# Six of sixteen copies of transposed probabilities on DVE in the last two slots, and earlier in its queue

## The chip, the cores and the metric

The kernel runs on the 8 NeuronCores of one Trainium2 chip, with the same program and different data on each core. A core has five engines with a queue each: PE (TensorE, matrix products and transposes), ACT (ScalarE), DVE (VectorE), POOL (GpSimd) and SP (SyncE, which here issues the transfers). The engines wait for each other by semaphores. The metric is device microseconds of the slowest core.

## The reference, cut to what matters

A decoder of two layers on 8 sequences of 256 tokens with 128 features. The stretch of time that the change touches is the cross attention of layer 0: 16 heads of 8 features, with a bias from a matrix of distances, and a softmax over 256 keys.

```python
def reference(x, ctx_1024, fside_BxSxS2_0, ...):      # x (8, 256, 128); 16 heads of 8
    # layer 0: gated recurrence, cross attention (below), mixture of 8 experts
    # layer 1: linear attention, mLSTM, mixture of 8 experts
...
        scores = jnp.einsum('bhqd,bhkd->bhqk', q, k)
        distance_bias = -jnp.log(distances + 1e-09) * jnp.abs(distance_scaling)
        scores = scores + distance_bias[:, None, :, :]
        attn = jax.nn.softmax(scores, axis=-1)
        out = jnp.einsum('bhqk,bhkd->bhqd', attn, v)
        out = out.transpose(0, 2, 1, 3).reshape(b, sq, e)
        return out @ Wo.T + bo
```

## The kernel before

**Slots and units.** Each core finishes its own sequence, but the routing of layer 0's experts has a capacity over all sequences, so each core computes attention for all eight: eight *slots*, its own first. A slot is cut into 16 *units* (UNITS): a unit is one half of the 256 queries and two heads. So there are 128 units, numbered through; slot 6 has 96 to 111 and slot 7 has 112 to 127. Everything is float32 but the scores' operands.

**A unit's way through the engines.** PE computes scores(n) into one of two banks (line 1057, bank SCORE + n % 2). DVE adds the distance bias and takes the row minimum (line 1598, two instructions per unit, from the bank to `mix` and `mneg`; each is followed by a short read of the accumulator). I call it bias(n). ACT takes the exponential (line 801, two per unit, tile `prob`): exp(n). PE transposes the four 128x128 blocks (line 1076) into one of two banks TURN + n % 2: turn(n). The turned block of 128x512 goes from PSUM to SBUF, into tile `pT` with six buffers: copy(n), by ACT (line 788) or by DVE (line 1581). PE weighs the values with it, four units at a time, 32 small products (line 1098): weigh(o) for units 4o to 4o+3.

**Who waits for whom.** scores(n) wait for bias(n-2), because of the two banks (line 1054). bias(n) waits for scores(n) and for exp(n-4) (lines 1589 to 1591). exp(n) waits for bias(n) and turn(n-4). turn(n) waits for exp(n) and copy(n-2) (`wait_copied`, line 1061). copy(n) waits for turn(n) and for the weighing that frees its buffer. weigh(o) waits for its four copies.

**The order in each queue.** Each engine's instructions come from generators, one for each kind of work (recurrence, projections, attention, outcome of a slot, experts). A generator yields a key ahead of each step, and `together` always takes the generator with the least key. Keys count slots; `unit_at` gives a unit's key, and I write keys in units here. Within one generator the order is that of its code, whatever its keys are. The attention generators give these orders for step n:

- PE: scores(n+2), then the weighing of units n-7 to n-4 if n-4 is 3 modulo 4, then turn(n-2).
- ACT: exp(n), and at n+0.58 copy(n-3) if it is ACT's (`copied_by_act`).
- DVE: bias(n), and at key n+1.02 copy(n-3) if it is DVE's, then bias(n+1). So the copy of unit n has the key n+4.02 and stands between bias(n+3) and bias(n+4).

ACT_COPIES gives ACT the copies 2 to 15 of each slot's 16; DVE has 0 and 1. After the last unit a second loop makes the copies that are left (line 1603 on DVE, keys n+0.49).

**What else runs in the last two slots.** The experts 4 to 7 of layer 0: PE's up products (line 1180, two per expert), ACT's tanh (line 837), DVE's product with it (line 1729, `hid`, two per expert), PE's down product (line 1161), ACT's copy of the result (line 842). In DVE's queue the products of line 1729 have the keys 105.9 and 108.8 (expert 4), 111.04 and 113.28 (expert 5), 115.84 and 118.08 (expert 6), 120.64 and 122.88 (expert 7). PE's second up product of an expert waits for DVE's first product, and the down product for the second. The outcome of the slot before (lines 1131, 817, 1635 to 1664) is also done there. The end of slot 7's projections lies in the beginning of slot 6: DVE's second cast of the keys and queries (line 1574, key 99.68) releases a subtraction on POOL (line 645), after which SP sends `qk_p` to DRAM and loads it back, spread, into `qr` and `kr` for slot 7 (`bounce_qk`, line 494); scores(112) are the first that need it. SP's queue issues layer 1's expert weights behind that.

Of the kernel before, what the change touches and what calls it, by code (L numbers as in the profile page):

```python
# [37 lines left out]
UNITS = NT * (H // 2)  # L38
ALL_UNITS = SLOTS * UNITS
# [22 lines left out]
TURN_LAG, COPY_LAG, WEIGH_LAG = 2, 3, 4  # L62

ACT_COPIES = (2, 3, 4, 5, 6, 7, 8, 9, 10, 11, 12, 13, 14, 15)


HV = HD + 1
# [18 lines left out]
    return int(np.prod(shape))  # L86


def copied_by_act(unit):
    return unit % UNITS in ACT_COPIES  # L90


def together(*lanes):
# [25 lines left out]
def decoder(nc, a, out):  # L119
    with ExitStack() as ctx:  # L120
# [3 lines left out]
        def sig(name, per):  # L124
            return Signal(nc, ctx, name, per)
# [214 lines left out]
        p_turned = sig("p_turned", UNITS)  # L340
        pT_dve = sig("pT_dve", UNITS - len(ACT_COPIES))
        pT_act = sig("pT_act", len(ACT_COPIES))
        pv_done = sig("pv_done", OCTETS)
# [71 lines left out]
        def unit_at(unit):  # L415
            return unit / UNITS
# [497 lines left out]
        def _(pe):  # L914
            def tok(n):
                return slice(n * P, (n + 1) * P)

            def half(n):
                return slice(n * S, (n + 1) * S)
# [119 lines left out]
            def attention():  # L1039
                def scores(unit):  # L1040
                    k, u = divmod(unit, UNITS)
                    qt, hp = divmod(u, H // 2)
                    if unit == 0:
                        pe.wait_ge(half_in[0], 32 * PARTS)
                    elif unit == H // 4:
                        pe.wait_ge(half_in[1], 32 * PARTS)
                    elif unit == UNITS:
                        pe.wait_ge(half_in[0], 64 * PARTS)
                    elif unit == UNITS + H // 4:
                        pe.wait_ge(half_in[1], 64 * PARTS)  # L1050
                    elif u == 0:
                        pe.wait_ge(qr_in.sem, qr_in.at(k - 2, qr_in.per))
                    if unit >= 2:
                        pe.wait_ge(s_biased.sem, unit - 1)
                    for j in range(2):
                        h = 2 * hp + j
                        last = nc.tensor.matmul(bank[SCORE + unit % 2][:, half(j)], qr[:, k % 2, h, tok(qt)], kr[:, k % 2, h, :],  # L1057
                                                start=True, stop=True)
                    last.then_inc(s_psum.sem, 1)

                def wait_copied(unit):

                    k, u = divmod(unit, UNITS)
                    by_act = sum(copied_by_act(n) for n in range(u + 1))
                    if copied_by_act(unit):
                        pe.wait_ge(pT_act.sem, pT_act.at(k, by_act))
                    else:
                        pe.wait_ge(pT_dve.sem, pT_dve.at(k, u + 1 - by_act))

                def turn_probs(unit):  # L1070
                    pe.wait_ge(p_ready.sem, unit + 1)
                    if unit >= 2:
                        wait_copied(unit - 2)
                    for j in range(2):
                        for kt in range(NT):
                            last = nc.tensor.transpose(bank[TURN + unit % 2][:, tok(NT * j + kt)], prob[:, unit % PROB_RING, j, tok(kt)], ident[:])  # L1076
                    last.then_inc(p_turned.sem, 1)

                def weigh(octet):

                    k, q = divmod(octet, OCTETS)
                    qt, t = divmod(q, H // 8)
                    if q == 0:
                        pe.wait_ge(v_ready.sem, v_ready.at(k, 1))
                        if k >= 1:

                            pe.wait_ge(value_ready.sem, k)
                    for n in range(4):
                        wait_copied(4 * octet + n)
                    for kt in range(NT):  # L1090
                        for h in range(8 * t, 8 * t + 8):
                            r, g, m = SPOT[h]
                            unit, j = 4 * octet + (h % 8) // 2, h % 2
                            first = kt == 0 and h == FIRST_IN_GROUP[g]
                            left = (h + 1) * GROUP - m * HV
                            window = v_pad[:, k % V_RING, kt].rearrange("p h c -> p (h c)")[:, left:left + GROUP]
                            to = r * S + qt * P
                            last = nc.tensor.matmul(bank[VALUE][g * GROUP:(g + 1) * GROUP, to:to + P], window,  # L1098
                                                    pT[:, unit % PT_RING, tok(NT * j + kt)], start=first, stop=kt == NT - 1,
                                                    tile_position=(0, g * GROUP), skip_group_check=True)  # L1100
                    last.then_inc(pv_done.sem, 1)

                yield unit_at(-1)
                scores(0)
                scores(1)
                for unit in range(ALL_UNITS + WEIGH_LAG):
                    yield unit_at(unit)
                    if unit + 2 < ALL_UNITS:
                        scores(unit + 2)
                    yield unit_at(unit + 0.38)  # L1110
                    if WEIGH_LAG < unit and (unit - WEIGH_LAG) % 4 == 3:
                        weigh((unit - WEIGH_LAG) // 4)
                    yield unit_at(unit + 0.19)
                    if TURN_LAG <= unit < ALL_UNITS + TURN_LAG:
                        turn_probs(unit - TURN_LAG)
# [255 lines left out]
        def _(dve):  # L1371
# [16 lines left out]
            def alone():  # L1388
                dve.sem_inc(passed_dve, 1)
# [186 lines left out]
            def attention():  # L1576
                def turned_copy(unit):
                    dve.wait_ge(p_turned.sem, unit + 1)
                    if unit >= PT_RING:
                        dve.wait_ge(pv_done.sem, (unit - PT_RING) // 4 + 1)  # L1580
                    nc.vector.tensor_copy(pT[:, unit % PT_RING], bank[TURN + unit % 2][:]).then_inc(pT_dve.sem, 1)

                for unit in range(ALL_UNITS):
                    yield unit_at(unit)
                    k, u = divmod(unit, UNITS)
                    qt, hp = divmod(u, H // 2)
                    if u == 0:
                        dve.wait_ge(bias_ready.sem, k + 1)
                    dve.wait_ge(s_psum.sem, unit + 1)
                    if unit >= SC_RING:  # L1590
                        dve.wait_ge(p_ready.sem, unit - SC_RING + 1)
                    alone()
                    for j in range(2):
                        if j == 1:
                            yield unit_at(unit + 0.10)
                            alone()
                        col = qt * H + 2 * hp + j
                        last = nc.vector.tensor_tensor_reduce(sc[:, unit % SC_RING, j], bank[SCORE + unit % 2][:, j * S:(j + 1) * S],  # L1598
                                                              nb[:, k, qt], 1.0, BIG, ALU.add, ALU.min, mneg[:, k % 2, col:col + 1])
                    last.then_inc(s_biased.sem, 1)  # L1600
                    yield unit_at(unit + 1.02)
                    if unit >= COPY_LAG and not copied_by_act(unit - COPY_LAG):
                        turned_copy(unit - COPY_LAG)
                for unit in range(ALL_UNITS, ALL_UNITS + COPY_LAG):
                    yield unit_at(unit + 0.49)
                    if not copied_by_act(unit - COPY_LAG):
                        turned_copy(unit - COPY_LAG)
# [252 lines left out]
            def second_moe():  # L1860
# [13 lines left out]
                for e in range(NE):  # L1874
# [5 lines left out]
                    dve.wait_ge(expert_added.sem, e + 1)  # L1880

            course(opening, rnn, proj, attention, outcome, own_route, first_moe, combine, middle, tail, second_moe)


# [99 lines left out]
```

## Time and profile before

| | us |
|---|---|
| median of 3 runs | 347.52 |
| lowest and highest run | 341.99, 348.0 |
| profiled execution | 340.43 |
| its span on the slowest core (core 7) | 338.7 |
| spans of the 8 cores | 332.5 to 338.7 |
| busy on core 7: PE, ACT, DVE, POOL | 303.1, 243.6, 232.6, 69.5 |

The profile is that of core 7. The span is from its first to its last instruction; 340.43 - 338.7 = 1.7 us lie around it. Times are counted from the start of the span. Busy PE is not PE at its peak, since matrix products are pipelined and their ends are modelled. In the rows below an instruction's line is its line in the kernel, and `[0.94 <-PE ...]` says for how long the engine had been idle and what ended that. Several equal instructions in a row are put together (x4). A row of the windows has the stretch, its length, the busy us of PE, PE's weight loads, DVE, ACT and POOL (each with its count of instructions), the granted clock of PE as a share of 2.4 GHz, the busy share of the DMA engines and GB/s. Slots 6 and 7 lie between about 196 and 253 us.

### The profile page before, as it was taken

Reading aid. Unit: us, or ns where it says so; the run is one execution under the profiler, and the core shown is the slowest. Engines: PE = TensorE matmul, PEld = TensorE weight load, DVE = VectorE, ACT = ScalarE, POOL = GpSimd, SP = SyncE. Lnnn points to the kernel's source line nnn. Section 1 sums busy time; section 2 is a strip of 40 time slices with the busy share of each in tenths; the row PEclk is TensorE's granted clock in tenths of the full one; section 3 lists DMA queues with packets and bytes.
Section 4 is the critical chain, followed back from the end, with each engine's and each line's share of the span. In section 5 each row is a group of like instructions: output and inputs, shape, how many; then the busy total and the mean of one; then the engine's idle time right before and its main releaser. Section 6 shows DMA issues by size and latency. Waiting matters only on the chain.

```text
span 338.7 us, 8409 instructions; the slowest of 8 cores (332.5 to 338.7 us)
## 1 busy us (share of the span) xinstructions
PE 303.1 (90%) x2821; PEld 251.2 (74%) x2821; DVE 232.6 (69%) x973; ACT 243.6 (72%) x560; POOL 69.5 (21%) x95
## 2 busy tenths in 40 slices
PE   1887778999899999999999989999978998979996
PEld 1676557777778887878888867789857785857995
DVE  3567767689979979989969968667528584542112
ACT  1784696999899999989989989888862321314541
POOL 4133232052241250250250140000000230220000
PEclk9999997999999999999999999999999999987999
DMA  7745159439248128416015115931120000000000
GB/s 188 242 136 138 32 137 276 134 105 198 60 120 208 33 66 184 114 56 149 3 46 135 26 38 140 273 95 37 63 63 2 0 0 2 0 0 2 2 2 15
DMA packets 27003, 29.83 MB, mean 88 GB/s; under 512 B 2984, under 2 KB 21808, under 8 KB 25968
## 3 DMA queue, kind: packets, MB, share of 16 engines
q1 hardware_dynamic: 26960, 29.29, 32.6%
q8 instruction: 23, 0.38, 0.5%
q14 instruction: 20, 0.16, 0.2%
HBM read 24.95 MB, written 4.33 MB: 86 GB/s over the span
## 4 chain that ended last, share of the span: by engine, by line
PE 65%; DVE 10%; ACT 7%; issue 7%; DMA 6%; SPq 2%; POOL 2%; DVEq 0%; POOLq 0%; ACTq 0%
PE bank L1076 12%; PE bank L1161 8%; PE bank L1098 8%; PE bank L1057 6%; PE bank L1347 5%; PE bank L938 4%; PE bank L1180 4%; DMA kr<-bounce_k 3%; ACT prob L801 2%; PE bank L947 2%; ACT pT L788 2%; PE bank L930 2%; PE bank L1131 2%; DMA rnn_pack<-in_rnn_pack 2%; PE bank L925 1%
## 5 line engine op out<-in xcount | busy, mean ns | idle before, releaser
L801 ACT ACTIVATE prob<-mix,mneg 128x256 f32<-128x256 f32 x256 | 120.3, 511 | 10.1 <-DVE mneg L1598 10.0
L1598 DVE CUSTOM_DVE_ANT_0 mix<-bank,nb 128x256 f32<-128x256 f32 x256 | 97.1, 418 | 20.6 <-PE bank L1057 19.0
L1076 PE MATMUL bank<-rnn_pack,prob 128*128 128x128 f32 x512 | 79.0, 277 | 3.9 <-ACT pT L788 3.7
L1076 PEld LDWEIGHTS bank<-rnn_pack,prob 128*128 128x128 f32 x512 | 58.4, 141 | 14.7 <-issue 6.4
L788 ACT COPY pT<-bank 128x512 f32<-128x512 f32 x112 | 64.9, 580 | 6.2 <-PE bank L1076 6.2
L1057 PE MATMUL bank<-kr,qr 72*128 72x256 bf16 x256 | 49.4, 274 | 6.2 <-DVE mneg L1598 3.5
L1098 PE MATMUL bank<-pT,v_pad 128*32 128x128 f32 x1024 | 35.2, 279 | 3.4 <-ACT pT L788 3.1
L1098 PEld LDWEIGHTS bank<-pT,v_pad 128*32 128x32 f32 x1024 | 26.9, 111 | 12.0 <-ACT pT L788 7.0
L1057 PEld LDWEIGHTS bank<-kr,qr 72*128 72x128 bf16 x256 | 23.4, 99 | 15.5 <-DVE mneg L1598 6.9
L1161 PE MATMUL bank<-w_down,hid 128*128 128x128 f32 x256 | 31.1, 275 | 0.0
L1161 PEld LDWEIGHTS bank<-w_down,hid 128*128 128x128 f32 x256 | 30.2, 192 | 0.4
L925 PE MATMUL bank<-idle_zeros 128*128 128x256 f32 x120 | 28.8, 385 | 1.0 <-ACT y_exp L848 1.0
L938 PE MATMUL bank<-n_rnn_xnT,rnn_pack 128*128 128x256 f32 x96 | 28.6, 411 | 1.1 <-ACT n_rnn_xnT L717 1.1
L925 PEld LDWEIGHTS bank<-idle_zeros 128*128 128x128 f32 x120 | 21.9, 190 | 4.2 <-ACT y_exp L848 1.1
L907 ACT ACTIVATE hid<-bank,later_pack 128x256 f32<-128x256 f32 x32 | 13.4, 471 | 14.5 <-PE bank L1347 14.3
L725 ACT ACTIVATE mix<-bank,b_rnn_half 128x256 f32<-128x256 f32 x48 | 20.8, 476 | 3.3 <-PE bank L938 3.3
L1598 DVE DVE_READ_ACCUMULATOR2_ANT mneg<- 128x1 f32 x256 | 21.2, 83 | 0.0
L938 PEld LDWEIGHTS bank<-n_rnn_xnT,rnn_pack 128*128 128x128 f32 x96 | 17.3, 206 | 3.8 <-ACT n_rnn_xnT L717 1.7
L1877 DVE SCALAR_TENSOR_TENSOR x_e<-bank,gate,x_e 128x128 f32<-128x128 f32 x16 | 4.9, 346 | 20.2 <-PE bank L1161 20.2
L1347 PE MATMUL bank<-n_moe_xnT,w_up 128*128 128x256 f32 x64 | 18.0, 435 | 0.0
L642 POOL TENSOR_TENSOR mix<-mix,qk_p 128x512 f32<-128x512 f32 x7 | 8.1, 1160 | 45.0 <-DVE qk_p L1571 45.0
L1180 PE MATMUL bank<-n_moe_xnT,w_up 128*128 128x256 f32 x64 | 16.6, 381 | 0.6 <-DVE hid L1729 0.6
(269 smaller groups left out, 433.4 us busy)
## 6 DMA issues: line engine op xcount, KB each, us to landing
w_up<-in_w_up SPq DMA_DIRECT2D x8, 512.0 KB, 7.3
w_down<-in_w_down SPq DMA_DIRECT2D x8, 512.0 KB, 8.5
qr<-bounce_q SPq DMA_DIRECT2D x18, 192.0 KB
kr<-bounce_k SPq DMA_DIRECT2D x18, 192.0 KB
nb<-in_dist SPq DMA_DIRECT2D x8, 256.0 KB, 5.0
bounce_k<-qk_p SPq DMA_DIRECT2D x8, 192.0 KB, 2.5
bounce_q<-qk_p SPq DMA_DIRECT2D x7, 192.0 KB, 2.2
kr<-bounce_k SPq DMA_DIRECT2D x12, 96.0 KB
```

The costliest lines, as they stand in the source:

```text
L725: ins = nc.scalar.activation(dst[:, e], gate_bank(k, g)[:, e * S:(e + 1) * S], ACT.Tanh, bias=b_rnn_half[:, g * EH + e:g * EH + e + 1], sc ...
L788: nc.scalar.copy(pT[:, unit % PT_RING], bank[TURN + unit % 2][:]).then_inc(pT_act.sem, 1)
L801: last = nc.scalar.activation(prob[:, unit % PROB_RING, j], sc[:, unit % SC_RING, j], ACT.Exp, scale=-1.0, bias=mneg[:, k % 2, col:col + 1])
L925: nc.tensor.matmul(bank[idle][:, 0:S], idle_zeros[:, 0:P], idle_zeros[:], start=True, stop=True)
L938: ins = nc.tensor.matmul(gate_bank(k, g)[:, half(e)], w_rnn[:, c * P:(c + 1) * P], n_rnn.xnT[:], start=True, stop=True)
L1057: last = nc.tensor.matmul(bank[SCORE + unit % 2][:, half(j)], qr[:, k % 2, h, tok(qt)], kr[:, k % 2, h, :], start=True, stop=True)
L1076: last = nc.tensor.transpose(bank[TURN + unit % 2][:, tok(NT * j + kt)], prob[:, unit % PROB_RING, j, tok(kt)], ident[:])
L1098: last = nc.tensor.matmul(bank[VALUE][g * GROUP:(g + 1) * GROUP, to:to + P], window, pT[:, unit % PT_RING, tok(NT * j + kt)], start=first, ...
L1161: last = nc.tensor.matmul(to[:, tok(n)], hid[:, e % HID_RING, c, tok(n)], w_down[:, e, c], start=(c == 0), stop=(c == FC - 1))
L1180: last = nc.tensor.matmul(moe_bank(e, bank[RNN])[:, half(c)], w_up[:, e, f:f + P], n_moe.xnT[:], start=True, stop=True)
L1347: last = nc.tensor.matmul(bank[2 * (e % 2) + c2][:, half(c)], w_up[:, e, f:f + P], n_moe.xnT[:], start=True, stop=True)
L1598: last = nc.vector.tensor_tensor_reduce(sc[:, unit % SC_RING, j], bank[SCORE + unit % 2][:, j * S:(j + 1) * S], nb[:, k, qt], 1.0, BIG, AL ...
```

## The change

Two new constants give the last two slots (units 96 to 127) their own list: ACT copies 2, 3, 4, 6, 7, 8, 10, 11, 12 and 14, so DVE has 0, 1, 5, 9, 13 and 15. `wait_copied` counts the copies of each engine over all units instead of slot by slot, as the slots no longer have the same number. In DVE's queue the key of the copies of these units goes from n+4.02 to n+3.62. The loop behind the last unit is as it was.

```diff
@@ -62,6 +62,7 @@
 TURN_LAG, COPY_LAG, WEIGH_LAG = 2, 3, 4
 
 ACT_COPIES = (2, 3, 4, 5, 6, 7, 8, 9, 10, 11, 12, 13, 14, 15)
+LATE_SLOTS, LATE_ACT_COPIES = 2, (2, 3, 4, 6, 7, 8, 10, 11, 12, 14)
 
 
 HV = HD + 1
@@ -86,8 +87,12 @@
     return int(np.prod(shape))
 
 
+def in_late_slot(unit):
+    return unit >= ALL_UNITS - LATE_SLOTS * UNITS
+
+
 def copied_by_act(unit):
-    return unit % UNITS in ACT_COPIES
+    return unit % UNITS in (LATE_ACT_COPIES if in_late_slot(unit) else ACT_COPIES)
 
 
 def together(*lanes):
@@ -1061,11 +1066,11 @@
                 def wait_copied(unit):
 
                     k, u = divmod(unit, UNITS)
-                    by_act = sum(copied_by_act(n) for n in range(u + 1))
+                    by_act = sum(copied_by_act(n) for n in range(unit + 1))
                     if copied_by_act(unit):
-                        pe.wait_ge(pT_act.sem, pT_act.at(k, by_act))
+                        pe.wait_ge(pT_act.sem, by_act)
                     else:
-                        pe.wait_ge(pT_dve.sem, pT_dve.at(k, u + 1 - by_act))
+                        pe.wait_ge(pT_dve.sem, unit + 1 - by_act)
 
                 def turn_probs(unit):
                     pe.wait_ge(p_ready.sem, unit + 1)
@@ -1598,7 +1603,7 @@
                         last = nc.vector.tensor_tensor_reduce(sc[:, unit % SC_RING, j], bank[SCORE + unit % 2][:, j * S:(j + 1) * S],
                                                               nb[:, k, qt], 1.0, BIG, ALU.add, ALU.min, mneg[:, k % 2, col:col + 1])
                     last.then_inc(s_biased.sem, 1)
-                    yield unit_at(unit + 1.02)
+                    yield unit_at(unit + (0.62 if in_late_slot(unit - COPY_LAG) else 1.02))
                     if unit >= COPY_LAG and not copied_by_act(unit - COPY_LAG):
                         turned_copy(unit - COPY_LAG)
                 for unit in range(ALL_UNITS, ALL_UNITS + COPY_LAG):
```

## Rows read from the trace of the kernel before

**Rows 1.** Windows, three stretches: busy us of each engine, granted clock, DMA share, GB/s

```profile
204.40:212.50 8.10, 7.40 (x78) 5.64 (x76) 6.27 (x31) 8.10 (x20) 0.00 (x0) 1.00 0.69 161
212.50:244.40 31.90, 30.64 (x358) 26.81 (x359) 20.92 (x89) 27.49 (x63) 0.22 (x1) 1.00 0.36 103
244.40:252.60 8.20, 5.80 (x94) 4.42 (x93) 2.97 (x15) 6.08 (x13) 0.22 (x1) 1.00 0.38 122
```

**Rows 2.** Chain of work that ended last, 203 to 253 us: shares by line

```profile
by line: PE bank L1076 17.0%; PE bank L1098 14.7%; PE bank L1161 14.3%; issue 12.4%; PE bank L1180 10.9%; ACT pT L788 9.9%; ACT prob L801 8.8%; PE bank L1057 4.9%; PE bank L1131 3.6%; DVE hid L1729 1.2%; ACT hid L837 1.0%; PE bank L925 0.6%
```

**Rows 3.** Groups by line, 203 to 253 us: busy, mean ns, idle time before

```profile
L788 ACT COPY pT<-bank 128x512 f32<-128x512 f32 x28 | 16.2, 581 | 1.7 <-PE bank L1076 1.7
...
L1729 DVE SCALAR_TENSOR_TENSOR hid<-hid,bank 128x512 f32<-128x512 f32 x8 | 5.5, 686 | 5.5 <-ACT hid L837 5.5
...
L1581 DVE COPY pT<-bank 128x512 f32<-128x512 f32 x3 | 2.1, 689 | 1.7 <-PE bank L1076 1.7
```

**Rows 4.** Timeline of all engines around copy 97: start us, us, instructions, idle before

```profile
202.03 0.66 PE L1076 MATMUL bank<-rnn_pack,prob 128*128 128x128 f32 x4
...
202.72 0.69 DVE L1581 COPY pT<-bank 128x512 f32<-128x512 f32 x1 [0.94 <-PE bank L1076]
...
203.33 0.41 DVE L1598 CUSTOM_DVE_ANT_0 mix<-bank,nb 128x256 f32<-128x256 f32 x1
...
204.13 0.51 ACT L801 ACTIVATE prob<-mix,mneg 128x256 f32<-128x256 f32 x1 [0.19 <-DVE mneg L1598]
```

**Rows 5.** Timeline of PE, slots 6 and 7

```profile
208.31 0.66 PE L1076 MATMUL bank<-rnn_pack,prob 128*128 128x128 f32 x4
...
213.54 0.66 PE L1076 MATMUL bank<-rnn_pack,prob 128*128 128x128 f32 x4
...
214.76 1.95 PE L1161 MATMUL bank<-w_down,hid 128*128 128x128 f32 x16
...
219.46 1.13 PE L1180 MATMUL bank<-n_moe_xnT,w_up 128*128 128x256 f32 x4 [0.56 <-DVE hid L1729]
...
221.75 0.66 PE L1076 MATMUL bank<-rnn_pack,prob 128*128 128x128 f32 x4
...
223.12 1.95 PE L1161 MATMUL bank<-w_down,hid 128*128 128x128 f32 x16
...
225.77 0.60 PE L1076 MATMUL bank<-rnn_pack,prob 128*128 128x128 f32 x4
...
226.87 0.39 PE L1057 MATMUL bank<-kr,qr 72*128 72x256 bf16 x2
...
227.59 1.08 PE L1098 MATMUL bank<-pT,v_pad 128*32 128x128 f32 x32 [0.33 <-ACT pT L788]
...
236.76 0.66 PE L1076 MATMUL bank<-rnn_pack,prob 128*128 128x128 f32 x4
...
237.47 1.03 PE L1180 MATMUL bank<-n_moe_xnT,w_up 128*128 128x256 f32 x4
...
243.73 0.66 PE L1076 MATMUL bank<-rnn_pack,prob 128*128 128x128 f32 x4
```

**Rows 6.** Timeline of ACT: exponentials of units 105 and 125

```profile
209.71 0.92 ACT L801 ACTIVATE prob<-mix,mneg 128x256 f32<-128x256 f32 x2
...
244.90 0.91 ACT L801 ACTIVATE prob<-mix,mneg 128x256 f32<-128x256 f32 x2
```

**Rows 7.** Timeline of DVE: cast and copy of 96; timeline of PE: scores 112

```profile
199.51 0.42 DVE L1574 CAST qk_p<-mix 128x512 bf16<-128x512 f32 x1
...
200.40 0.69 DVE L1581 COPY pT<-bank 128x512 f32<-128x512 f32 x1 [0.47 <-PE bank L1076]
...
218.07 0.38 PE L1057 MATMUL bank<-kr,qr 72*128 72x256 bf16 x2
```

**Rows 8.** Windows and timeline of PE in the second slot

```profile
50.00:58.00 8.00, 6.30 (x63) 5.14 (x62) 6.25 (x31) 5.10 (x12) 0.92 (x2) 0.79 0.95 249
...
51.96 0.39 PE L1057 MATMUL bank<-kr,qr 72*128 72x256 bf16 x2 [1.70 <-DVE mneg L1598]
```

## The prediction

> **What bounds the kernel now.** I read first the windows over the last two slots of attention, cut where the chain of work that ended last changes its character [rows 1]. From 204.4 to 212.5 us ACT is busy 8.10 of 8.10 us and PE 7.40. From 212.5 to 244.4 PE is busy 30.64 of 31.90 and ACT 27.49: here PE also carries four experts. From 244.4 to 252.6 the pipeline drains: PE 5.80 and ACT 6.08 of 8.20. DVE has the most room everywhere (6.27, 20.92 and 2.97). The chain over this stretch says the same by line [rows 2]: transposes, weighing and the experts on PE lead, the exponentials (L801) and copies (L788) of ACT hold 8.8% and 9.9%, and DVE's own lines hardly appear. So at first sight there is spare DVE and little spare PE and ACT.
>
> The next thing to read is not a busy time but an order. I number the units 96 to 111 (slot 6) and 112 to 127 (slot 7). Counting the PE transposes back from the last, turn(127), gives each its unit. DVE's queue holds, unit after unit, bias(n+3), then the copy of unit n if it is DVE's, then bias(n+4). bias(n+4) is the input of ACT's exp(n+4), and PE's scores(n+6) wait for it too, since there are two score banks. Nothing passes a waiting copy on DVE. So when the copy of unit n is on DVE, bias(n+4) cannot start until PE has done turn(n); when it is on ACT, bias(n+4) does not wait for that at all. The busy share of DVE doesn't show this.
>
> The kernel before has this already, for copies 0 and 1 of each slot, and the trace shows the price at unit 97 [rows 4]. DVE has nothing to do for 0.94 us ahead of the copy, waiting for PE. turn(97) ends at 202.03 + 0.66 = 202.69, the copy starts 0.03 later, bias(101) 0.61 after it, and exp(101) starts at 204.13, after 0.19 of idle that DVE's result ended. From the end of turn(n) to exp(n+4) that is **1.44 us**: 0.03 to start, 0.61 for the copy, 0.80 for the bias and the step to ACT. I use 1.44 for scores(n+6) as well, and 1.32 for whatever DVE does next behind that bias (1.44 less the 0.08 and 0.04 with which the bias ends and reaches ACT; an estimate from this group).
>
> **The change part by part.** It takes copies 5, 9, 13 and 15 of the two slots from ACT, eight in all: units 101, 105, 109, 111, 117, 121, 125, 127. A copy is 0.581 us on ACT and 0.689 on DVE [rows 3].
>
> *The Trainium skill, "VectorE: DVE Perf Modes", section on the TRN2 errata, has PSUM-to-SBUF costs of 120 cycles plus one per element on VectorE and 172 on ScalarE at their clocks, which for 512 elements is an estimate of 0.658 and 0.570 us. The measured rows say 0.689 and 0.581, and they decide; by the page each copy on the path would be 0.03 shorter and the sum below 5.4 instead of 5.6.*
>
> The queue position goes from key n+4.02 to n+3.62. In neither place does bias(n+4) come ahead of the copy, as it is yielded by the same generator. What does change places is other DVE work with keys between: the expert products of L1729 (0.686 us) at 108.8 and 120.64 now stand behind the copies of 105 and 117 (108.62 and 120.62), and the cast L1574 of the keys and queries of slot 7 (99.68) stands behind the copy of 96.
>
> Now each copy, with turn(n) from [rows 5], against the first thing that it makes late:
>
> 101: turn ends 208.31 + 0.66 = 208.97, so exp(105) not before 210.41; it was at 209.71 [rows 6]. ACT has no idle time here, so **+0.70**. (This has ACT's saved copy in it: exp(105) would else have been free to come earlier.)
>
> 105: turn ends 214.20. Copy from 214.23, then the expert product from 214.84 to 215.53, and the down product of expert 4 on PE at about 215.56; it was at 214.76 [rows 5]: **+0.80**. Behind it, at 219.46, PE has a wait of 0.56 for DVE; from none to all of it may swallow the lateness, and I take half, **-0.28**.
>
> 109: turn ends 222.41. Behind the copy and bias(113) stands the product of expert 5, from 223.73 to 224.42, then the down product at 224.45 in place of 223.12: **+1.33**.
>
> 111: turn ends 226.37, scores(117) at 227.81 in place of 226.87, a gap of 0.94 on PE. PE had 0.33 of waiting in any case before the weighing at 227.59: **+0.61**.
>
> 117: turn ends 237.42; the product of expert 7 stands directly behind the copy, 238.06 to 238.75, and PE's up product starts at 238.78 in place of 237.47: **+1.31**.
>
> 121: turn ends 244.39, exp(125) at 245.83 in place of 244.90 [rows 6], in a stretch where ACT releases PE: **+0.93**.
>
> 125 and 127 are in the drain, where no bias follows; turn, copy and weighing follow one another there, and the copy is 0.69 in place of 0.58: 2 x 0.11, **+0.22**.
>
> Sum: 0.70 + 0.80 - 0.28 + 1.33 + 0.61 + 1.31 + 0.93 + 0.22 = 5.62, **5.6 us longer**. The profiled execution, 340.43 us, becomes 346.0, its span 338.7 becomes 344.3. Bounds of the sum: if the wait of 0.56 swallows as much as it can and copies 109 and 117 cost only the gap of 0.94 that 111 shows, and the drain nothing, 0.70 + 0.24 + 0.94 + 0.61 + 0.94 + 0.93 = 4.4; if nothing is swallowed, at 111 and 105 too, and 101 costs PE's 0.94, 5.90 + 0.33 + 0.24 = 6.5.
>
> The cast costs nothing on this path. It started at 199.51 and now follows the copy of 96 (200.40 + 0.61), 1.50 us later [rows 7], and everything behind it moves with it: POOL's subtraction, the three bounce transfers, six loads of qr and kr on SP's queue, and the expert weights queued behind those. Scores(112), which need these loads, were at 218.07. Even if they had landed only then, they now land at 219.57, and by copies 101 and 105 scores(112) is itself 1.50 later. Without that cover the cast costs at most 1.5. The waits on counts (wait_copied) are the same waits with other numbers. The 0.58 us of ACT's time that a copy takes turns, where it is freed, into idle time of ACT, because its next input is late.
>
> The runs shown are 341.99 to 348.0, median 347.52, all above the profiled 340.43. I put the forecast on the lowest of them, 341.99 + 5.6 = **347.6 us**; on the median it would be 353.1.
>
> **The rivals.** *ACT's freed time counts (faster).* In the two stretches where ACT leads, the moved copies are 101 and 121; at 0.58 each that is 1.2 us, and in the middle PE's whole idle time is 31.90 - 30.64 = 1.26: together 2.4 at most, 338.0 on the profiled scale. For it: ACT at 100% from 204.4 to 212.5 with DVE at 77%. Against: it needs bias(n+4) done by the time ACT has finished exp(n+3), and the 1.44 us after turn(n) says that it isn't; if turn(n) ended 0.70 us earlier against ACT (the term of 101), it would be, and this rival decides. *The Trainium skill, "Perfetto Trace Analysis", "Identifying the Most-Contended Engine", says to relieve the engine with the highest occupancy first; in these two stretches that reading favours this rival.* Chance 0.10.
>
> *Hidden (no change).* PE has long products between turn(n) and scores(n+6), as at unit 97, where the outcome of a slot covers most of the 1.44. If experts cover the gaps at 105, 109 and 117, and ACT's freed time pays for the rest, the time stays within 1 us of 340.4. Against: at 105 and 117 the products that should cover are what is late. Chance 0.12.
>
> *The gaps cost clock (slower still).* In the second slot PE waited 1.70 us for DVE's bias at 51.96, and the granted clock over 50 to 58 was 0.79, so that PE was for a part of it at 1.2 in place of 2.4 GHz [rows 8]; that is 8 x 0.21 = 1.7 us of full speed. The two largest new gaps are 1.33 and 1.31. If each brings such an episode, 5.6 + 3.4 = 9.0 us, 349.4. For it: all that stretch now runs at 1.00. Against: in the drain PE is idle for 2.40 of 8.20 us and the clock stays at 1.00 [rows 1], and the new gaps are shorter than 1.70. Chance 0.12.
>
> **How the numbers follow.** The forecast has 0.66, the others 0.10, 0.12 and 0.12. Its own range is 4.4 to 6.5 us longer: 346.4 to 348.5 on the lowest run, 344.8 to 346.9 on the profiled scale. The range for the time reaches below to about no change (341), which leaves out most of the faster rival, and above to the forecast on the median of the runs, 353.5, which takes in the first clock episode and the spread of the runs. 2% is 6.8 us, about what a measurement of this kernel can tell from no change. Slower by more than that: the clock rival and an upper tail of the forecast, 0.12 + 0.09 = 0.21. Faster by more: no case reaches it, 0.02. Within: 0.77.
>
> **What would show it.** In the changed kernel's timeline, DVE's copies of 101, 105, 109, 111, 117 and 121 should each have idle time before them that turn(n) ended, ACT's exp(n+4) should have idle time ended by DVE's mneg, and PE's scores (L1057) or expert products waits for DVE of about 0.9 to 1.3 us, six in all, where now there is the one of 0.56. ACT's busy time over the two slots should fall by some 4 us and its idle time rise by more. It would be wrong if bias(n+4) runs before the copy, if PE's idle time stays as it is, or if the stretch from 204.4 to 252.6 isn't longer by 4.4 to 6.5 us. A granted clock below 1.00 there would be the clock rival; a wait of scores(112) for a DMA would be the cast.

## The result and the profile after

| | before | after |
|---|---|---|
| median of 20 runs, us | 344.60 | 347.81 |
| lowest run | 341.19 | 345.12 |
| profiled execution | 340.43 | 350.17 |
| spans of the 8 cores in it | 332.5 to 338.7 | 341.5 to 348.4 |

The changed kernel takes **1.0147 times** the time of the one before, 95% interval 1.0113 to 1.0181. At 342 us, near which the lower half of the runs of the kernel before lie, that is 5.0 us, 3.9 to 6.2. (The ratio leaves out executions in which a disturbance had slowed one die; the medians above contain them.) The forecast was 5.6 us more, and 347.6 us for the time. That 347.6 lies beside the median of 347.81 is luck: it was put on the lowest run that was known, 341.99, and the lowest run is now 345.12.

The whole time varies by several us from run to run and core to core, because the opening and the last hundred us do. One stretch does not: from the start of the weighing of units 92 to 95 to the start of the weighing of units 124 to 127, the last. I call it *the stretch*; it holds everything that the change touches except the copy of unit 96 and what that holds back. In the kernel before it took 50.52 or 50.53 us on each of the eight cores. The timeline of PE on core 7 of the kernel before has its two ends:

```profile
201.01 1.08 PE L1098 MATMUL bank<-pT,v_pad 128*32 128x128 f32 x32 [0.43 <-ACT pT L788]
...
251.53 1.08 PE L1098 MATMUL bank<-pT,v_pad 128*32 128x128 f32 x32 [0.77 <-ACT pT L788]
```

And this is PE's timeline on core 7 of the changed kernel (its lines are numbered some 5 higher: scores are L1062, transposes L1081, weighing L1103, up and down products L1185 and L1166). The rows answer to [rows 5, 7], in the same order, with the ends of the stretch and four scores between them:

```profile
201.33 1.08 PE L1103 MATMUL bank<-pT,v_pad 128*32 128x128 f32 x32 [0.43 <-ACT pT L793]
...
208.62 0.66 PE L1081 MATMUL bank<-rnn_pack,prob 128*128 128x128 f32 x4
...
210.75 0.39 PE L1062 MATMUL bank<-kr,qr 72*128 72x256 bf16 x2 [0.81 <-DVE mneg L1603]
...
216.67 2.02 PE L1166 MATMUL bank<-w_down,hid 128*128 128x128 f32 x16 [0.75 <-DVE hid L1734]
...
220.06 0.38 PE L1062 MATMUL bank<-kr,qr 72*128 72x256 bf16 x2
...
221.09 1.13 PE L1185 MATMUL bank<-n_moe_xnT,w_up 128*128 128x256 f32 x4 [0.20 <-DVE hid L1734]
...
225.51 0.39 PE L1062 MATMUL bank<-kr,qr 72*128 72x256 bf16 x2 [0.81 <-DVE mneg L1603]
...
226.20 2.02 PE L1166 MATMUL bank<-w_down,hid 128*128 128x128 f32 x16 [0.30 <-DVE hid L1734]
...
230.99 0.39 PE L1062 MATMUL bank<-kr,qr 72*128 72x256 bf16 x2 [0.81 <-DVE mneg L1603]
...
231.31 1.08 PE L1103 MATMUL bank<-pT,v_pad 128*32 128x128 f32 x32
...
242.51 1.13 PE L1185 MATMUL bank<-n_moe_xnT,w_up 128*128 128x256 f32 x4 [1.16 <-DVE hid L1734]
...
250.99 0.39 PE L1062 MATMUL bank<-kr,qr 72*128 72x256 bf16 x2 [0.81 <-DVE mneg L1603]
...
257.81 1.08 PE L1103 MATMUL bank<-pT,v_pad 128*32 128x128 f32 x32 [0.87 <-DVE pT L1586]
```

257.81 - 201.33 = 56.48: the stretch is **5.96 us longer**. It begins 0.32 later on this core, so a row here is late by its start, less that in [rows 5], less 0.32. Four scores, for units 107, 115, 117 and 127, now wait 0.81 us each for DVE's mneg, where none did. Two down products wait 0.75 and 0.30 for DVE's hid, and an up product 1.16. The wait of 0.56 in [rows 5] has shrunk to 0.20. Scores(112), at 220.06, wait for nothing.

DVE's timeline on core 7 around the copy of unit 101 has the cause of the first wait:

```profile
209.31 0.69 DVE L1586 COPY pT<-bank 128x512 f32<-128x512 f32 x1 [2.29 <-PE bank L1081]
...
209.92 0.41 DVE L1603 CUSTOM_DVE_ANT_0 mix<-bank,nb 128x256 f32<-128x256 f32 x1
...
210.60 0.68 DVE L1734 SCALAR_TENSOR_TENSOR hid<-hid,bank 128x512 f32<-128x512 f32 x1
```

DVE had nothing to do for 2.29 us ahead of the copy. turn(101) ends at 208.62 + 0.66 = 209.28, the copy starts 0.03 later, the bias of unit 105 0.61 behind it, and the expert's product behind that. ACT's timeline has what comes of it, all six times:

```profile
210.72 0.91 ACT L806 ACTIVATE prob<-mix,mneg 128x256 f32<-128x256 f32 x2 [1.06 <-DVE mneg L1603]
...
217.25 0.91 ACT L806 ACTIVATE prob<-mix,mneg 128x256 f32<-128x256 f32 x2 [1.29 <-DVE mneg L1603]
...
225.49 0.91 ACT L806 ACTIVATE prob<-mix,mneg 128x256 f32<-128x256 f32 x2 [1.41 <-DVE mneg L1603]
...
230.97 0.51 ACT L806 ACTIVATE prob<-mix,mneg 128x256 f32<-128x256 f32 x1 [0.85 <-DVE mneg L1603]
...
243.18 0.51 ACT L806 ACTIVATE prob<-mix,mneg 128x256 f32<-128x256 f32 x1 [1.99 <-DVE mneg L1603]
...
250.97 0.91 ACT L806 ACTIVATE prob<-mix,mneg 128x256 f32<-128x256 f32 x2 [2.19 <-DVE mneg L1603]
```

exp(105) starts 210.72 - 209.28 = 1.44 after turn(101), to the hundredth what [rows 4] gave. The idle times ahead of the six exponentials sum to 1.06 + 1.29 + 1.41 + 0.85 + 1.99 + 2.19 = 8.79 us. The groups by line, core 7, over a window that answers to that of [rows 3], show it as totals (the last number is idle time before, with what ended it):

```profile
L806 ACT ACTIVATE prob<-mix,mneg 128x256 f32<-128x256 f32 x57 | 26.6, 505 | 9.3 <-DVE mneg L1603 9.3
...
L793 ACT COPY pT<-bank 128x512 f32<-128x512 f32 x20 | 11.4, 570 | 1.0 <-PE bank L1081 1.0
...
L1062 PE MATMUL bank<-kr,qr 72*128 72x256 bf16 x50 | 9.6, 274 | 3.2 <-DVE mneg L1603 3.2
...
L1586 DVE COPY pT<-bank 128x512 f32<-128x512 f32 x11 | 7.6, 691 | 15.7 <-PE bank L1081 15.7
```

ACT's exponentials had 0.9 us of such idle time before, and PE's scores none. ACT now has 20 copies in the window in place of 28, and DVE 11 in place of 3, with 15.7 us of idle time in front of them. The windows that answer to [rows 1], cut at the same events:

```profile
204.71:213.53 8.82, 7.41 (x78) 5.70 (x77) 6.53 (x32) 7.76 (x19) 0.00 (x1) 1.00 0.75 185
213.53:250.50 36.97, 32.29 (x362) 27.08 (x362) 23.46 (x93) 25.74 (x59) 0.22 (x1) 1.00 0.33 96
250.50:258.88 8.38, 5.26 (x88) 4.02 (x89) 4.69 (x21) 4.52 (x10) 0.22 (x1) 1.00 0.24 69
```

ACT, which had no idle time at all in the first of them, now has 8.82 - 7.76 = 1.06. Over the three, ACT is busy 38.03 us in place of 41.67, so the copies did leave it, and DVE 34.68 in place of 30.15. Everything shows at a granted clock of 1.00 on this core. But on cores 0, 1, 5 and 6 the stretch took 57.76 to 57.80 us, 1.3 more than on the other four, all of it behind the weighing of units 120 to 123. These are windows, and then PE's timeline, of core 1:

```profile
252.13:254.13 2.00, 1.02 (x8) 0.58 (x6) 1.97 (x12) 1.03 (x3) 0.00 (x0) 1.00 1.10 350
254.13:256.13 2.00, 0.85 (x10) 0.68 (x14) 1.13 (x7) 2.00 (x6) 0.00 (x0) 0.84 0.13 32
256.13:258.13 2.00, 2.00 (x34) 1.62 (x27) 0.00 (x0) 0.91 (x3) 0.00 (x0) 0.50 0.00 0
258.13:260.13 2.00, 1.64 (x12) 1.44 (x10) 1.17 (x3) 0.59 (x1) 0.00 (x0) 0.80 0.00 0
```

```profile
253.12 0.39 PE L1062 MATMUL bank<-kr,qr 72*128 72x256 bf16 x2 [0.81 <-DVE mneg L1603]
...
254.62 0.63 PE L1081 MATMUL bank<-rnn_pack,prob 128*128 128x128 f32 x4 [0.67 <-ACT pT L793]
...
255.90 1.94 PE L1103 MATMUL bank<-pT,v_pad 128*32 128x128 f32 x32 [0.65 <-ACT pT L793]
...
261.26 1.08 PE L1103 MATMUL bank<-pT,v_pad 128*32 128x128 f32 x32 [0.88 <-DVE pT L1586]
```

PE waits 0.81, 0.67 and 0.65 us as the pipeline empties, and then the granted clock falls: 0.84, 0.50 and 0.80 in three windows of 2 us, that is, down to the lower of the two levels, 1.2 GHz. The weighing at 255.90, that of units 120 to 123, takes 1.94 us, where the one at 261.26 takes 1.08. The transfers don't tell these cores from the others: in the 2 us around the first of these waits the DMA share is 1.10 on core 0 too, whose clock fell, and 1.09 on core 7, whose clock stayed.

### The profile page after: what moved, and what is told of

It reads as the page before. It is cut to its first block, busy times and chain, and to the rows that moved or that the text cites. A ratio compares the mean times of both kernels' runs of the same rounds, so it can differ in the third digit from the quotient of the medians.

```text
span 348.4 us, 8409 instructions; the slowest of 8 cores (341.5 to 348.4 us)
## 1 busy us (share of the span) xinstructions
PE 304.6 (87%) x2821; PEld 251.3 (72%) x2821; DVE 237.1 (68%) x981; ACT 240.0 (69%) x552; POOL 69.5 (20%) x95
## 4 chain that ended last, share of the span: by engine, by line
PE 65%; DVE 13%; issue 8%; ACT 7%; DMA 3%; POOL 1%; SPq 1%; DVEq 0%; POOLq 0%; ACTq 0%
PE bank L1081 12%; PE bank L1103 9%; PE bank L1166 8%; PE bank L1062 6%; PE bank L1352 4%; PE bank L943 4%; PE bank L1185 4%; ACT prob L806 2%; DVE mix L1603 2%; PE bank L935 2%; PE bank L1136 2%; PE bank L952 2%; DMA rnn_pack<-in_rnn_pack 2%; DMA qr<-bounce_q 2%; ACT pT L793 2%
## 5 line engine op out<-in xcount | busy, mean ns | idle before, releaser
L1081 PE MATMUL bank<-rnn_pack,prob 128*128 128x128 f32 x512 | 80.0, 279 | 3.9 <-ACT pT L793 3.4
L1081 PEld LDWEIGHTS bank<-rnn_pack,prob 128*128 128x128 f32 x512 | 59.5, 143 | 14.6 <-issue 6.4
L793 ACT COPY pT<-bank 128x512 f32<-128x512 f32 x104 | 60.1, 578 | 7.1 <-PE bank L1081 7.0
L1062 PE MATMUL bank<-kr,qr 72*128 72x256 bf16 x256 | 50.2, 279 | 13.3 <-DVE mneg L1603 7.4
L1062 PEld LDWEIGHTS bank<-kr,qr 72*128 72x128 bf16 x256 | 23.5, 101 | 23.9 <-DVE mneg L1603 10.8
L1103 PE MATMUL bank<-pT,v_pad 128*32 128x128 f32 x1024 | 34.6, 275 | 3.2 <-ACT pT L793 2.0
L1103 PEld LDWEIGHTS bank<-pT,v_pad 128*32 128x32 f32 x1024 | 26.4, 109 | 11.5 <-issue 6.6
L1166 PE MATMUL bank<-w_down,hid 128*128 128x128 f32 x256 | 31.3, 276 | 1.0 <-DVE hid L1734 1.0
L1586 DVE COPY pT<-bank 128x512 f32<-128x512 f32 x24 | 16.5, 689 | 22.4 <-PE bank L1081 22.4
L1166 PEld LDWEIGHTS bank<-w_down,hid 128*128 128x128 f32 x256 | 30.2, 192 | 1.9 <-issue 1.5
L1185 PE MATMUL bank<-n_moe_xnT,w_up 128*128 128x256 f32 x64 | 16.7, 383 | 1.4 <-DVE hid L1734 1.4
```

Source lines behind the costliest of these rows:

```text
L793: nc.scalar.copy(pT[:, unit % PT_RING], bank[TURN + unit % 2][:]).then_inc(pT_act.sem, 1)
L1166: last = nc.tensor.matmul(to[:, tok(n)], hid[:, e % HID_RING, c, tok(n)], w_down[:, e, c], start=(c == 0), stop=(c == FC - 1))
L1185: last = nc.tensor.matmul(moe_bank(e, bank[RNN])[:, half(c)], w_up[:, e, f:f + P], n_moe.xnT[:], start=True, stop=True)
```

## The experiments

Since the stretch comes out the same to about 0.02 us on every core that keeps its clock, I take it as the instrument, beside the whole time where a version was timed. "Drain" is its last part, from the weighing of units 120 to 123 on: 3.83 us before, 4.04 or 5.3 after.

**The distribution without the key (e1_key_back).**

```diff
-                    yield unit_at(unit + (0.62 if in_late_slot(unit - COPY_LAG) else 1.02))
+                    yield unit_at(unit + 1.02)
```

> The changed kernel with the old key n+4.02 in DVE's queue; its six copies of sixteen stay. Measure: from the start of the weighing of units 92 to 95 to that of units 124 to 127, which is 50.5 us on all cores before the change and 56.5 (four cores) or 57.8 (four cores) after it. Theory A (a copy on DVE holds back the next bias, and the earlier key also holds back the expert products at 105 and 117): the products at 105 and 117 are on time again; 0.70 for 101, nothing for 105, -0.28, 1.45 for 109, 0.64 for 111, 0.73 for 117 (through ACT's exp(121)), 0.93 for 121, 0.21 in the drain: 54.9, about 1.6 below the changed kernel. Theory B (the key makes no difference, the copies cost as such): 56.5. Theory C (the key is the whole cause): 50.5 to 51.

Measured: 54.80 us (54.79 to 54.81 on the eight cores). Theory A holds; the key alone is not the cause, and it has a part of it. PE's waits over the stretch, by what ended them (sum, times, longest):

```profile
PE bank L1062 <- DVE mneg L1603: 3.2, 4, 0.8
...
PE bank L1166 <- DVE hid L1734: 0.3, 1, 0.3
...
PE bank L1185 <- DVE hid L1734: 0.2, 1, 0.2
```

The four waits of scores for DVE's mneg are still there; those for the expert products are down to 0.3 and 0.2 (after the change they were 1.0 and 1.4). The earlier key puts copies 105 and 117 ahead of products whose input was already there (in the changed kernel, core 7, ACT's tanh for them ended at 214.28 and 239.52, and the two copies began at 215.24 and 241.17), which costs 56.48 - 54.80 = 1.68 us.

**The key without the distribution (e2_key_alone).** The kernel before, with the key n+3.62 for the last two slots' copies 0 and 1.

```diff
-                    yield unit_at(unit + 1.02)
+                    yield unit_at(unit + (0.62 if unit - COPY_LAG >= ALL_UNITS - 2 * UNITS else 1.02))
```

> The kernel before with the earlier key n+3.62 alone, for the two DVE copies of each of the last two slots. Theory A: the cast of slot 7's keys and queries runs 1.5 us later, and expert 6's first product waits behind copy 112, but PE needs neither at once: 50.5 (50.4 to 50.7) from weighing to weighing. Theory C (the key is the cause): 53 or more. If the late cast mattered, scores(112) would show a wait for the DMA of qr or kr.

Measured: 50.52 or 50.53 on all cores, nothing. The cast does stand behind the copy of 96 now (on core 7 at 205.03, the copy at 204.42), but no scores on PE have a wait in the stretch: the late cast, and the transfers that wait for it, are hidden.

**One copy (e3_only_121).**

```diff
-    return unit % UNITS in ACT_COPIES
+    return unit % UNITS in ACT_COPIES and unit != 121
```

> The kernel before with the copy of unit 121 alone moved to DVE, old key. Theory A: exp(125) not before 1.44 us after the end of turn(121), 0.93 later than before: 51.45 from weighing to weighing where the clock stays, and where the new gap ahead of scores(127) brings PE's clock down in the drain, as on four cores of the changed kernel, 52.7. A theory that a copy on DVE only costs its longer duration gives 50.6; one that ACT's freed time counts gives 50.0.

Measured: 51.43 to 51.45 on the eight cores, 0.92 above the kernel before, and no core's clock fell. In PE's timeline, scores(127) show the price:

```profile
248.15 0.39 PE L1062 MATMUL bank<-kr,qr 72*128 72x256 bf16 x2 [0.81 <-DVE mneg L1603]
```

**The same copies, one place later (e4_behind_bias).** DVE makes the same six copies, behind bias(n+4) in place of ahead of it.

```diff
-                    if unit >= COPY_LAG and not copied_by_act(unit - COPY_LAG):
-                        turned_copy(unit - COPY_LAG)
+                    for lag in (COPY_LAG + 1, COPY_LAG):
+                        if unit >= lag and not copied_by_act(unit - lag) and copied_late(unit - lag) == (lag > COPY_LAG):
+                            turned_copy(unit - lag)
+def copied_late(unit):
+    return unit in (101, 105, 109, 111, 117, 121)
```

> The changed kernel with the copies of 101, 105, 109, 111, 117 and 121 one place later in DVE's queue: behind bias(n+4) and ahead of bias(n+5). The same copies on the same engine, same durations. Theory A: the six gaps vanish, bias(n+5) has one unit more of time, and ACT's freed time counts a little: 49.5 from weighing to weighing (48.7 to 50.3), 1 us below the kernel before and 7 below the changed one; total ratio to before about 0.997. Theory B (DVE copies cost as such, being slower and on a slower path out of PSUM): still 55 or more.

Measured: 49.68 or 49.69 on the eight cores, 6.80 below the changed kernel and 0.84 below the one before. This settles the cause: engine, count and duration of the copies are those of the change, and only their place differs. In DVE's timeline, core 7 (line numbers are 4 or 5 higher again), both instructions of bias(105) now come first, and the copy of 101 waits 1.50 us. PE's up product that needs the expert's product behind it starts at 211.89 without a wait:

```profile
208.26 0.42 DVE L1607 CUSTOM_DVE_ANT_0 mix<-bank,nb 128x256 f32<-128x256 f32 x1
...
208.62 0.42 DVE L1607 CUSTOM_DVE_ANT_0 mix<-bank,nb 128x256 f32<-128x256 f32 x1
...
210.55 0.69 DVE L1590 COPY pT<-bank 128x512 f32<-128x512 f32 x1 [1.50 <-PE bank L1085]
...
211.15 0.68 DVE L1739 SCALAR_TENSOR_TENSOR hid<-hid,bank 128x512 f32<-128x512 f32 x1
```

PE's waits over the stretch have none for mneg any more:

```profile
PE bank L1107 <- ACT pT L797: 1.3, 3, 0.7
PE bank L1085 <- ACT pT L797: 0.8, 2, 0.4
PE bank L1085 <- DVE pT L1590: 0.4, 1, 0.4
PE bank L1189 <- DVE hid L1739: 0.2, 1, 0.2
```

The whole time did not follow: 1.0069 times that of the kernel before, interval 1.0020 to 1.0118; the mean span over all cores is 338.2 us in place of 337.1. The stretch can't explain this; e7 comes back to it.

**Give 121 back (e5_121_back).** The changed kernel with `or unit == 121` in `copied_by_act`.

> The changed kernel with the copy of unit 121 given back to ACT; the other seven stay on DVE. From weighing 23 to weighing 31. Theory A: the gap of 0.81 ahead of scores(127) and 0.93 of the time go away, 55.5 on the cores where the clock stays. Clock theory (the fall to half clock in the drain on four cores of the changed kernel needs that gap together with the two waits of 0.6 behind it, which the kernel before also has): 55.5 on all eight cores. If the fall came from the rest of the change, some cores would still show about 56.8.

Measured: 55.55 to 55.57 on all eight cores: 0.92 less, and no core's clock fell. The longest wait of the change, for copy 117, is still there:

```profile
244.63 1.13 PE L1185 MATMUL bank<-n_moe_xnT,w_up 128*128 128x256 f32 x4 [1.16 <-DVE hid L1734]
```

**Other units (e6_mod4).**

```diff
-LATE_SLOTS, LATE_ACT_COPIES = 2, (2, 3, 4, 6, 7, 8, 10, 11, 12, 14)
+LATE_SLOTS, LATE_ACT_COPIES = 2, (2, 3, 5, 6, 7, 9, 10, 11, 13, 14, 15)
-                    yield unit_at(unit + (0.62 if in_late_slot(unit - COPY_LAG) else 1.02))
+                    yield unit_at(unit + 1.02)
```

> Old key, old place ahead of bias(n+4), but other units: DVE has copies 0, 1, 4, 8 and 12 of the last two slots, so 100, 104, 108, 116, 120 and 124 move. Behind turn(n) of a unit n that is 0 modulo 4 PE has a weighing of 1.02 us ahead of the next transposes, and bias(n+4) is ready before PE or ACT gets to it (100: 207.72 against exp(104) at 207.96; 104: 213.57 against 214.02; 108: 220.34 against 221.55; 120: 242.22 against 242.45; 116: 237.03 against 236.55, with ACT's freed copy to pay for it). Theory A: no gap, 50.3 from weighing to weighing (49.8 to 50.7). A theory by which each copy on DVE costs about 0.8 wherever it is: 55.

Measured: 50.41 or 50.42, 0.11 below the kernel before. Six copies on DVE, ahead of bias(n+4), cost nothing where PE has a weighing between turn(n) and the scores that need that bias. The only wait of PE for DVE in the whole stretch is this one:

```profile
222.72 1.13 PE L1185 MATMUL bank<-n_moe_xnT,w_up 128*128 128x256 f32 x4 [0.21 <-DVE hid L1734]
```

**A faster version (e7_behind_act_drain, e8_all_behind).** e4 with the copies of 125 and 127 back on ACT; then, beyond it, copies 0 and 1 of every slot behind bias(n+4) as well.

```diff
+    ... or unit in (125, 127)                            # in copied_by_act, both
+def copied_late(unit):
+    return unit in (101, 105, 109, 111, 117, 121)        # e7
+    return unit < 124                                    # e8
```

> The six copies behind bias(n+4) as before, and the copies of 125 and 127 in the drain back on ACT, so that six copies are moved. Theory A: the drain is 0.22 shorter than with the copies on DVE, 49.47 from weighing to weighing, 1.05 below the kernel before. The whole time 0.997 of the kernel before, if nothing behind the attention changes; if the longer time that was measured in the first run of this place came from the drain's DVE copies, it is gone here.

> As the run before, and also copies 0 and 1 of every slot go behind bias(n+4). Theory A: the waits that these copies put on bias(n+4) at each slot's start go away too. In the two last slots from weighing 23 on: 49.4 or a little less, since there weighing and outcome cover most of them; over the whole attention 0.1 to 0.5 us per slot, 1 to 4 us. The whole time 0.985 to 0.997 of the kernel before.

Measured: e7's stretch is 49.46 to 49.48, e8's 49.30 or 49.31. By the ratio both are a little faster than the kernel before, and so than the changed one: e7 takes 0.9958 (0.9921 to 0.9995) and e8 0.9932 (0.9883 to 0.9980) of its time. For e7 this is barely clear of no change: its mean span over all cores is 337.5 us beside 337.6, where e8's is 336.4. e8's gain ahead of the stretch was over-estimated: from the fourth weighing to the stretch, five slots, it is 132.6 us in place of 133.2, 0.6 or 0.12 for each, where 1 to 4 was expected for all eight. e4's drain is 4.04 and e7's 3.83, 0.21 as forecast, so the drain's two copies don't make up the 0.0069 of e4 by their own time. In e4's profiled execution six of eight cores took 85.3 to 87.0 us from the end of the stretch to the end of the span, and in the kernel before five of eight took 83.7 to 83.9; e7 has five of eight at 85.3 or more. This part, which no edit touches, has spells of low clock of its own. In the kernel before, the granted clock of core 5, which took 86.9 there, is 0.51 and 0.81 in two windows of 5 us from 300.08 on, and that of core 0, which took 83.8, is 0.78 and 0.88 from 294.51 on. These spells alone don't explain e4 either: seven of e8's eight cores took 85.3 or more, and e8 is the fastest. Why e4's whole time is longer stays open.

**The clock (e9_after_again, e10_117_121).** The changed kernel itself once more; and the kernel before with copies 117 and 121 alone on DVE, at the new key:

```diff
-    return unit % UNITS in (LATE_ACT_COPIES if in_late_slot(unit) else ACT_COPIES)
+    return unit % UNITS in ACT_COPIES and unit not in (117, 121)
```

> The changed kernel itself once more. Weighing 23 to weighing 30 is 52.44 on every core if the stage is as fixed as it was in all runs so far. What is asked is the drain: if the fall of PE's clock there belongs to this kernel's pattern of gaps, some of the eight cores show 57.8 and the others 56.5 again; if it was a chance of one execution, all show 56.5.

> The kernel before with copies 117 and 121 alone on DVE, with the new key, so that expert 7's first product stands behind copy 117. Theory A: the terms add up, 1.31 to 1.41 for 117 and 0.93 for 121: 52.8 (52.7 to 52.9) from weighing to weighing on cores that keep the clock. Clock theory (the gap of 1.16 for 117 and that of 0.81 for 121, within the last ten us ahead of the drain, bring the clock down on some cores, while 121 alone did not): 52.8 on some cores and 54.1 on others. If the earlier gaps of the change are needed too, 52.8 on all.

Measured: e9 has 52.43 to 52.45 up to the drain on all cores, and then 4.04 or 4.05 on two cores and 5.24 to 5.36 on six. e10 has 52.86 or 52.87 on three cores, as the terms add up, and 54.03 to 54.18 on five. On one of these five, core 6, the pair of transposes in the drain takes 1.59 us, where the kernel before needs 1.09:

```profile
254.57 1.59 PE L1081 MATMUL bank<-rnn_pack,prob 128*128 128x128 f32 x8
```

So the fall belongs to the pattern of gaps. The wait of 1.16 for copy 117 without that for copy 121 (e5), and the wait of 0.81 for copy 121 without that of 1.16 (e3, and e1, which has all four of 0.81), leave the granted clock at 1.00 on all eight cores. The two together, some 8 us apart, with the waits of the emptying pipeline behind them, bring it down on 4, 6 and 5 of 8 cores (the changed kernel, e9, e10). Each of these is one execution. Each fall costs 1.2 to 1.3 us. Why it comes on some cores and not on others stays open.

## Why the prediction came out as it did, step by step

| step | forecast, us | measured on core 7, us |
|---|---|---|
| 101: exp(105) late | 0.70 | 0.69 |
| 105: down product late | 0.80 | 0.90 |
| swallowed at the wait of 0.56 | -0.28 | -0.28 |
| 109: down product late | 1.33 | 1.45 |
| 111: weighing late | 0.61 | 0.64 |
| 117: up product late | 1.31 | 1.32 |
| 121: exp(125) late | 0.93 | 1.03 |
| drain | 0.22 | 0.21 |
| sum | 5.62 | 5.96 |

Each measured number is how late the named instruction is, as above, less the step before it: exp(105) is at 210.72 in place of 209.71 [rows 6] and the stretch 0.32 later, so 0.69; the down product at 216.67 in place of 214.76 is late by 1.59, so 0.90 more; and so on to the last weighing, late by 5.96.

**Right:** the place, the cause and the size. The 1.44 us of one existing copy [rows 4] gave the price of six new ones, and e4 shows that it is the place in the queue and not the engine that costs it. The cast's cover held (e2), and 125 and 127 cost only their longer duration. The errors that are left are almost all of one sign, so the sum doesn't fit by errors that cancel. That the swallowed part fits is luck, though: half of a possible 0.56 was a guess, with no reason given for the half. Of the signs that were named, all six late exponentials came; PE's waits for DVE's mneg or hid are seven beside the one that shrank, and 0.30 to 1.16 us long, not six of 0.9 to 1.3.

**Mis-sized, a little:** 105 and 109, by 0.10 and 0.12. I had the end of the expert's product on DVE right (it is 1.32 after turn(105), forecast 1.33), but the waiting down product began 0.14 and 0.15 after that end (216.53 to 216.67, and 226.05 to 226.20), and I had allowed 0.03. The extra 0.10 in the row of 121 isn't its own: the up product that waited for copy 117 took 1.13 us in place of 1.03 [rows 5], and all behind it is later by that. By itself copy 121 costs 0.92 (e3).

**Wrong:** the clock rival was set against the forecast, as one or the other, with 0.12 for it. It came beside the forecast, on about half of the cores. My reason against it, that in the kernel before PE is idle for 2.40 of 8.20 us in the drain at a clock of 1.00 [rows 1], counted only the drain; with two more gaps ahead of it a part of the same drain runs at half clock on these cores. My price was 1.7 us for each large gap, and it is 1.2 to 1.3 for the pattern, once. The place was wrong too: I had looked to 109 and 117 alone.

**How the whole time fits:** the stretch grew by 5.96 us on four cores and by 7.28 on four. The mean span over all cores rose by about as much, from 337.6 us (15 runs beside e7) to 343.5 (16 runs), 5.9; beside the 337.1 of the 9 runs with e4 it is 6.4. The ratio counts the slowest of eight cores in each run; it gives 5.0, with an interval that holds 5.9. Part of what the drain loses may come back later: the four cores of the changed kernel whose clock fell, and the six of e9, took 83.6 to 83.9 us from the end of the stretch to the end, none of them with the later spell of low clock that makes it 85.3 on others. In e10 three of the five did so too; the other two, cores 6 and 7, took 88.8, but there the granted clock is 0.81 in every window of 5 us from some 60 us behind the stretch to the end. That one follows from the other is not shown.

The rival in which ACT's freed time counts would have had the right sign with one place's difference: e4 and e7 are 0.84 and 1.05 us shorter in the stretch, where it had 2.4 at most. The bias of unit n+4 was not done when ACT wanted it, as the text said, and putting the copy behind it made it so.

## What to carry to other kernels

When work moves to an engine with spare time, read the place in its in-order queue before the busy share: list what stands behind the instruction that will wait, and who needs that next. A copy that waits for a late producer belongs behind the earliest work whose output the same producer is waiting for, and the one copy of this kind that a kernel already has gives the price of the others. Several short waits of TensorE can also cost clock where one of them does not: here those of 1.16 and 0.81 us did together, ahead of the waits at the end (e10), and neither did without the other (e5, e3).

## What the runs showed that was not expected

The stretch, with some 540 matrix products and five engines that wait for each other, comes out within 0.02 us on eight cores with different data and from one execution to the next, while the start of it varies from 198.3 to 209.9 us and what follows it from 83.6 to 88.8. A change of 0.1 us in such a part can be read from one profile, when the whole time can't show it in ten runs.

The granted clock went to 0.50 after waits of PE that were 1.16 us at the longest, with a busy PE between them, and in these runs only for certain combinations of them, and then on some of the cores and not on others in the same execution.
